# A first expert projection in three products of rounded parts, the split of its weights beside the heads, and a wait for the output moved

## The chip, the core and the metric

The kernel runs on one core of a Trainium2 chip. The metric is the device time of one execution in microseconds (us), the median of several runs. TensorE (PE) does the matrix products and has a row of its own for its weight loads (PEld); VectorE is DVE, ScalarE is ACT, GpSimd is POOL, and SyncE (SP) issues the transfers.

## What is computed

The input is x, 2 batches of 1024 tokens with 128 features, all in float32. A first half (modulated layer norm, attention with 16 heads of 64 over one shared key and value head, gated residual) is not touched by the change. The second half is, cut to what matters:

(attn is what 16 causal heads of 8 features give, wfull holds the weights of each token's best 2 of 8 experts)

```python
h = _rmsnorm(x, ln1_w)
...
x = x + jnp.einsum('bso,ho->bsh', attn, wo)
h = _rmsnorm(x, ln2_w).reshape(-1, HID)
logits = jnp.einsum('th,eh->te', h, gate_w)
...
for e in range(E):                   # E = 8, every expert for every token
    w1 = w13[e, :FFN]                # FFN = 256
    w3 = w13[e, FFN:]
    g = jax.nn.silu(h @ w1.T) * (h @ w3.T)
    out = out + jnp.einsum('tf,hf->th', g, w2[e]) * wfull[:, e:e + 1]
return x + out.reshape(B, S, HID)
```

## The kernel before

The program is written out by hand, engine by engine; nothing schedules it. Each engine runs its list in order and waits on semaphores (`wait_ge`); the order of each list is the order of the code.

The first 743 us are the layers up to the first attention's end (32 units, `UNITS`). Its scores are already made as products of rounded parts: the tiles QHL, KK and KL are of type float32r, a product of two such tiles is one instruction, and a score sums an upper, two mixed and a maximum term (L1271 to L1278).

Then come eight turns of the **heads** (`for J in range(HEADS)`, four for each batch), each in 12 steps (`FSTEPS`). In a step PE makes scores into SC (L1524, two buffers, `n % 2`), products for the row maxima into MX (L1326), which DVE reduces (L911, L914), and in every second step the weighted sums into PV (L1498). ACT takes the exponentials (L663) and, in step 6 of each turn, copies PV to OE (`sums2_out`, L650), which PE then turns into XP (`turn_out`, L1505). POOL masks (L409). The table BESIDE places single events of the layers ahead of the experts in a turn and step: the transposes of the normed rows ("h4", L1449 by way of L1151), their copy to HT by ACT with the norm's weight (L625), the router's eight products (L1453), whose result DVE copies (L1032). XP is one bank; `taken` waits until its last reader is through.

Last come the **experts**: a pass for each batch b over eight experts e. `up(e, t)` is one projection step, for one half c of the tokens and one half f of the 256 hidden values (t = 2c + f): two full float32 products of 128x128 weights (W13T) by 128x512 tokens (HT) into the two halves of SC[t % 2] (L1554, L1555). ACT takes silu of the first (L698), DVE multiplies it with the second into G (`gated`, in the trace under the helper's line L718). `down(e, c)` is eight products of 128x128 by W2T into MX (L1565), which DVE weighs and adds to ACC (`accumulate`). PE's list for one expert is

```python
up(e, 1)
later(e, 1)
up(e, 2)
down(e, 0)       # waits for gated(e, 1)
up(e, 3)
later(e, 3)
if e < E - 1:
    up(e + 1, 0)
down(e, 1)       # waits for gated(e, 3)
```

where `later` places the layers ahead of the experts of batch 1 into pass 0 (table LATER): four of 4 transposes each ("aot", "h4"), two of 4 products ("wo2") and the router's 8, seven in all. At the end of a pass DVE makes the result (`result`, three operations for each half of the tokens), SP writes it to memory (L303), and pass 1 clears ACC (L1082) after a wait for both of these transfers (L1081).

Of the kernel before, what the change touches and what calls it, by code (L numbers as in the profile page):

```python
# [5 lines left out]
F32 = mybir.dt.float32  # L6
# [7 lines left out]
NC = 2  # L14
# [43 lines left out]
for J in range(HEADS):  # L58
    BESIDE[J, 6] = [("out", J, 0)]
    if J:  # L60
# [5 lines left out]
        if J + 2 < HEADS:  # L66
# [3 lines left out]
         (3, 1): [("h4", 1, 0)], (3, 3): [("h4", 1, 1)], (4, 1): [("router", 1, 0)]}  # L70

STACK = {(0, 0): (1, 0), (0, 4): (1, 1), (0, 8): (2, 0)}
JOIN = {(0, 3): (0, 1), (0, 6): (1, 0), (0, 11): (1, 1)}
# [43 lines left out]
def build(nc, a_x, Wq, bq, Wk, bk, Wv, bv, Wo, bo, ln1, ln2, wqkv, wo, gate, w13, w2, cin, wmod, rope, out):  # L117
    with ExitStack() as ctx:
        def sb(name, shape, dt=F32):
            return ctx.enter_context(nc.sbuf_tensor(name, shape, dt))  # L120

        def ps(name, shape):
            return ctx.enter_context(nc.psum_tensor(name, shape, F32))

        def sem(name):
# [13 lines left out]
        wvs = sb("wvs", [128, DK])  # L139
        wos = sb("wos", [128, PAIRS, D])  # L140
        wqs = sb("wqs", [128, H * DK])
        bqs = sb("bqs", [128, PAIRS])
# [12 lines left out]
        ropes = sb("ropes", [128, NT, 2, HD])  # L155
        W13T = sb("W13T", [128, E, 2 * FFN])
        W2T = sb("W2T", [128, E, 2 * D])
# [63 lines left out]
        AO = [late[:, b, :].rearrange("p (t d) -> p t d", d=D) for b in range(B)]  # L221
        HT = [late[:, 2, :], late[:, 3, :]]
        KS = late[:, 3, :].rearrange("p (t g r) -> p t g r", t=NT, g=NG)
# [11 lines left out]
            ksz ks kT kTa kTd ktz kz1 qsj ta qta m2 m2red qsm tb qtb main2 exp2 tri2 pv2 ov ovt ao aoT aoTc  # L235
            wo2 h2b h4T h4Tc lg lgx lx rt wf up silu g down acc1 acc2 y out""".split()
        s = {n: sem("s_" + n) for n in names}
# [70 lines left out]
        def _(pool):  # L308
# [92 lines left out]
            for J in range(HEADS):  # L401
                for c in range(NC):
                    for kt in range(4 * c, 4 * c + 4):
                        pvi = 4 * c + kt
                        off, _ = rows(c, kt)
                        for hh in range(2):
                            pool.wait_ge(s["exp2"], J * ST2 + 2 * pvi + hh + 1)
                            blk = PX[pvi % 4][:, 2 * hh:2 * hh + 2, off:off + 128]
                            pool.affine_select(out=blk, in_=blk, compare_op=ALU.is_ge, fill=0.0, base=0,  # L409
                                               pattern=[[0, 2], [1, 128]], channel_multiplier=-1).then_inc(s["tri2"], 1)  # L410
                        if (J, pvi) == (0, 3):
                            rope_sum(4)
# [21 lines left out]
        def _(act):  # L434
# [174 lines left out]
            def beside(kind, n, c):  # L609
# [13 lines left out]
                if kind == "h4":  # L623
                    act.wait_ge(s["h4T"], 2 * n + c + 1)
                    act.activation(HT[n][:, c * CH:(c + 1) * CH], XP[:, :], ACT.Copy, scale=lns[:, 1:2]).then_inc(s["h4Tc"], 1)  # L625

# [25 lines left out]
            for J in range(HEADS):  # L652
                for step in range(FSTEPS):
# [11 lines left out]
                    for kind, n, c in BESIDE.get((J, step), []):  # L665
                        beside(kind, n, c)
                    if J and step == 2:
                        sums2_out(J - 1, 1)
# [44 lines left out]
        def _(dve):  # L713
# [298 lines left out]
            def beside(kind, n, c):  # L1012
# [13 lines left out]
                if kind == "wo2":  # L1026
                    own = half_of(c)
                    dve.wait_ge(s["wo2"], 2 * n + c + 1)
                    tt(H2[n][:, own, :], tiles(XP[:, :]), H2[n][:, own, :], ALU.add).then_inc(s["h2b"], 1)
                if kind == "router":  # L1030
                    dve.wait_ge(s["lg"], n + 1)
                    dve.tensor_copy(L8[:, :, :], XP[:, 0:NT * E].rearrange("p (t e) -> p t e", e=E)).then_inc(s["lgx"], 1)  # L1032
# [45 lines left out]
            for b in range(B):  # L1078
                dve.wait_ge(s["wf"], b + 1)
                if b:  # L1080
                    dve.wait_ge(s["out"], 16 * NC * b)  # L1081
                link(dve.memset(ACC[:, :, :], 0.0))  # L1082
# [7 lines left out]
                def accumulate(e, c):  # L1090
                    n = (b * E + e) * 2 + c
                    dve.wait_ge(s["down"], n + 1)
                    if n >= 2:
                        dve.wait_ge(s["acc2"], n - 1)
                    tt(TA[:, 4 * c:4 * c + 4, :], tiles(MX[:, c, :]),
                       WF[:, b, 4 * c:4 * c + 4, e:e + 1].to_broadcast([128, 4, D]), ALU.mult).then_inc(s["acc1"], 1)
# [37 lines left out]
        def _(pe):  # L1134
# [285 lines left out]
            def beside(kind, n, c):  # L1420
# [29 lines left out]
                if kind == "router":  # L1450
                    pe.wait_ge(s["h4Tc"], 2 * n + 2)
                    for t in range(NT):
                        ins = mm(XP[:, t * E:(t + 1) * E], HT[n][:, t * 128:(t + 1) * 128], gates[:, :], start=True, stop=True)  # L1453
                    ins.then_inc(s["lg"], 1)

            def taken(kind, n, c):
# [24 lines left out]
                if kind == "h4":  # L1481
                    pe.wait_ge(s["h4Tc"], 2 * n + c + 1)
                if kind == "router":
# [62 lines left out]
            for b in range(B):  # L1546
                def up(e, t):
                    n = (b * E + e) * 4 + t
                    if n >= 2:
                        pe.wait_ge(s["g"], n - 1)  # L1550
                    c, f = t // 2, t % 2
                    if b and n == b * E * 4:
                        pe.wait_ge(s["h4Tc"], 2 * b + 2)
                    mm(SC[:, t % 2, 0, :], W13T[:, e, f * 128:(f + 1) * 128], HT[b][:, c * CH:(c + 1) * CH], start=True, stop=True)  # L1554
                    mm(SC[:, t % 2, 1, :], W13T[:, e, FFN + f * 128:FFN + (f + 1) * 128], HT[b][:, c * CH:(c + 1) * CH],  # L1555
                       start=True, stop=True).then_inc(s["up"], 1)

# [69 lines left out]
```

## Time and profile before

| | |
|---|---|
| median of 3 runs | 1287.48 us (1284.69 to 1287.69) |
| the profiled execution | 1292.02 us, its span 1290.3 us |
| PE busy | 1194.4 us, 93% of the span |
| DVE, POOL, ACT busy | 786.5, 622.6, 600.8 us |
| mean granted clock of PE | 0.965 of full speed |
| heads | about 743 to 1097 us of the span |
| experts, pass 0 and pass 1 | from 1098 and from 1189 us to the end |

The profile is one execution, with every instruction's start and duration. Busy time is read with care: matmuls are pipelined, so a PE row's duration is longer than the distance to the next one, and it is the distance that counts. A figure in brackets behind a row is the idle time of the engine ahead of it, with what ended it.

### The profile page before, as it was taken

The numbers are of one execution on the slowest core, as the hardware profiler recorded it, in microseconds if no ns is written. First come the engines' busy times: TensorE is split into PE (matmuls) and PEld (weight loads), VectorE is DVE, ScalarE is ACT, GpSimd is POOL, SyncE is SP. The second block draws the span as 40 slices with busy tenths as digits, with TensorE's granted clock in tenths as the row PEclk, the third lists the DMA queues.
The fourth block names the chain that finished last, engine by engine and source line by source line (L and its number), as shares of the span: only waits on it lengthen the run. The fifth ranks groups of instructions, "written<-read, shape, count | busy, mean of one in ns | idle before, by whom it ended". The sixth has DMA issues, their size and how long they took to land.

```text
span 1290.3 us, 18160 instructions
## 1 busy us (share of the span) xinstructions
PE 1194.4 (93%) x6616; PEld 640.9 (50%) x6616; DVE 786.5 (61%) x1580; ACT 600.8 (47%) x874; POOL 622.6 (48%) x457
## 2 busy tenths in 40 slices
PE   5899999999999999999999778888999988999897
PEld 3445444455445454444445344454555543665564
DVE  6666666566665566555765466677676670456445
ACT  2255654445554455544465224455556556432121
POOL 1488878678977789777889410221112112000000
PEclk8799999999999999999999779999999999999899
DMA  5000000000000000000000000000000000000000
GB/s 187 1 2 1 2 1 1 1 2 1 1 1 1 1 2 1 1 1 1 1 1 1 1 0 1 1 1 1 1 2 1 2 1 1 2 1 9 9 1 17
DMA packets 9336, 8.35 MB, mean 6 GB/s; under 512 B 3104, under 2 KB 8736, under 8 KB 8992
## 3 DMA queue, kind: packets, MB, share of 16 engines
q1 hardware_dynamic: 9248, 7.19, 1.8%
q8 instruction: 53, 0.87, 0.3%
q14 instruction: 35, 0.29, 0.1%
HBM read 6.01 MB, written 1.05 MB: 5 GB/s over the span
## 4 chain that ended last, share of the span: by engine, by line
PE 82%; DVE 8%; issue 5%; ACT 3%; POOL 2%; DMA 1%; SPq 0%; ACTq 0%; DVEq 0%; POOLq 0%
PE SC L1278 18%; PE PV L1289 17%; PE MX L1326 6%; PE MX L1252 6%; PE PV L1498 5%; PE SC L1554 4%; PE MX L1565 4%; PE SC L1555 4%; PE SC L1524 4%; DVE M L914 3%; PE XP L1168 2%; PE XP L1296 2%; PE XP L1235 2%; POOL TS L395 2%; DVE MC L836 2%
## 5 line engine op out<-in xcount | busy, mean ns | idle before, releaser
L395 POOL TENSOR_TENSOR TS<-TS,P 128x1024 f32<-128x1024 f32 x192 | 456.9, 2380 | 84.7 <-ACT P L505 63.8
L836 DVE TENSOR_REDUCE MC<-MX 128x2 f32<-128x1024 f32 x246 | 301.3, 1225 | 167.9 <-PE MX L1252 165.9
L505 ACT ACTIVATE P<-SC 128x1024 f32<-128x1024 f32 x256 | 249.2, 1023 | 204.1 <-PE SC L1278 202.1
L1289 PE MATMUL PV<-P,V 128*64 128x512 f32 x1024 | 246.4, 602 | 0.0
L1278 PE MATMUL SC<-QHL,KK 64*128 64x512 f32 x1024 | 165.9, 402 | 0.0
L911 DVE CUSTOM_DVE_ANT_0 TS<-MX,tri 128x128 f32<-128x128 f32 (+3 forms) x256 | 119.7, 486 | 34.7 <-PE MX L1326 32.7
L409 POOL TENSOR_SCALAR_AFFINE_SELECT P<-P 128x256 f32<-128x256 f32 x64 | 26.0, 407 | 226.0 <-ACT P L663 226.0
L914 DVE TENSOR_REDUCE M<-MX 128x1 f32<-128x512 f32 x128 | 88.4, 691 | 70.1 <-PE MX L1326 67.3
L663 ACT ACTIVATE P<-SC 128x1024 f32<-128x1024 f32 (+1 forms) x96 | 87.0, 955 | 83.8 <-PE SC L1524 83.8
L1289 PEld LDWEIGHTS PV<-P,V 128*64 128x64 f32 x1024 | 64.9, 136 | 118.3 <-issue 90.4
L1252 PE MATMUL MX<-KK,QHL 64*128 64x512 f32 x492 | 112.8, 454 | 4.4 <-DVE MC L836 3.5
L1278 PEld LDWEIGHTS SC<-QHL,KK 64*128 64x128 f32 x1024 | 94.7, 187 | 42.9 <-issue 25.0
L392 POOL TENSOR_TENSOR TS<-P 128x1024 f32<-128x1024 f32 x32 | 75.7, 2365 | 67.8 <-ACT P L505 67.8
L1278 PE MATMUL SC<-QHL,KL 64*128 64x512 f32 x512 | 101.7, 393 | 0.0
L1278 PE MATMUL SC<-MWB,OM 64*128 64x512 f32 x512 | 101.4, 391 | 0.0
L698 ACT ACTIVATE P<-SC 128x512 f32<-128x512 f32 x64 | 38.2, 597 | 130.1 <-PE SC L1555 130.0
L1252 PEld LDWEIGHTS MX<-KK,QHL 64*128 64x128 f32 x492 | 46.9, 187 | 102.9 <-DVE MC L836 55.2
L1326 PE MATMUL MX<-QHL,QTA 128*128 128x512 f32 (+3 forms) x192 | 72.5, 438 | 26.9 <-DVE M L914 16.9
L718 DVE TENSOR_TENSOR P<-P,SC 128x512 f32<-128x512 f32 x64 | 43.8, 686 | 79.0 <-ACT P L698 78.9
L663 ACT ACTIVATE AT<-SC 128x512 f32<-128x512 f32 (+2 forms) x96 | 61.6, 670 | 61.4 <-PE SC L1524 60.7
L1554 PE MATMUL SC<-AT,W13T 128*128 128x512 f32 x128 | 66.7, 603 | 5.8 <-DVE P L718 5.8
L1565 PEld LDWEIGHTS MX<-W2T,P 128*128 128x128 f32 x512 | 62.0, 194 | 20.3 <-DVE P L718 16.8
(228 smaller groups left out, 1505.8 us busy)
## 6 DMA issues: line engine op xcount, KB each, us to landing
W13T<-in_L_ffn_w SPq DMA_DIRECT2D x1, 2048.0 KB, 8.9
X<-in_L_attn_x SPq DMA_DIRECT2D x2, 512.0 KB, 5.9
W2T<-in_L_ffn_w SPq DMA_DIRECT2D x1, 1024.0 KB, 10.0
MWB<-MR SPq DMA_DIRECT2D x64, 2.0 KB
out<-TS SPq DMA_DIRECT2D x4, 256.0 KB, 2.3
wqs<-in_L_attn_Wq SPq DMA_DIRECT2D x1, 512.0 KB, 4.1
wos<-in_L_attn_Wo SPq DMA_DIRECT2D x1, 512.0 KB, 6.1
AT<-in_L_wmod SPq DMA_DIRECT2D x1, 384.0 KB, 4.4
```

The lines of the kernel that those rows point to most:

```text
L395: pool.tensor_tensor(TS[:, U % 2, :], TS[:, U % 2, :], buf1(kt), ALU.add).then_inc(s["sum"], 1)
L505: act.activation(buf1(kt), SCW[:, kt % 2, :], ACT.Exp, scale=DK ** -0.5).then_inc(s["exp"], 1)
L663: act.activation(PX[step % 4][:, 2 * hh:2 * hh + 2, off:CH], SC[:, n % 2, :, off:CH], ACT.Exp, scale=HD ** -0.5).then_inc(s["exp2"], 1)
L836: dve.tensor_reduce(MC[:, i % 2, :, i // 2], place(T, i), AX_X, ALU.max).then_inc(s["mred"], 1)
L911: ins = dve.tensor_tensor_reduce(out=junk[:, n % 2, 0:w], in0=src, in1=tri[:, CH - w:CH], scale=1.0, scalar=-3.0e38, op0=ALU.add, op1=ALU. ...
L914: ins = dve.tensor_reduce(M2[:, t, g, 1:2], src, AX_X, ALU.max)
L1252: ins = mm(o[:, h, :], QH[T % QBUFS][own, t * 128:(t + 1) * 128], KK[b][own, kc * CH:(kc + 1) * CH], start=True, stop=True)
L1278: ins = mm(SC[:, kt % 2, h, :], k, q[own, :], start=(term == 0), stop=(term == 3))
L1289: ins = mm(PV[64 * h:64 * h + 64, :], V1[b][:, kt, :], buf1(kt)[:, h * CH:(h + 1) * CH], start=(kt == 0), stop=(kt == NT - 1))
L1326: mm(MX[:, n % 2, 0:w], QTA[:, t * 128:(t + 1) * 128], KT[J // HPG][g][:, k0:k0 + w], start=True, stop=True).then_inc(s["m2"], 1)
L1554: mm(SC[:, t % 2, 0, :], W13T[:, e, f * 128:(f + 1) * 128], HT[b][:, c * CH:(c + 1) * CH], start=True, stop=True)
L1565: ins = mm(MX[:, c, t * 128:(t + 1) * 128], G[:, c, f, t * 128:(t + 1) * 128], W2T[:, e, f * D:(f + 1) * D], start=(f == 0), stop=(f == 1))
```

## The change

The expert's first projection is written as three products of float32r tiles: upper weights by upper tokens, upper weights by lower tokens, lower weights by upper tokens. "Upper" is the value rounded to float32r, "lower" what is left of it. For this:

- ACT rounds W13T, expert by expert, into W13H (the place of QHL, which the heads of batch 1 do not use), in eight steps of the heads named by a new table SPLIT. POOL takes the difference into W13L, which lies in W13T's own place, two experts in each of the turns 4 to 7, after the mask of step 3.
- The copy of the tokens by ACT now rounds (HH), and DVE takes the lower part (HL) from the same bank XP, for both batches. What waited for the copy now waits for DVE's lower part (`h4L`).
- The router sums two full products, with HH and with HL, where it had one.
- The wait for the output's transfers moves from the clearing of ACC to the first write of TA, the tile that these transfers read, in expert 0 of pass 1.

The core of the diff, in the order of the file: tables and tiles, POOL's list, ACT's two places in the heads, DVE's three places, and PE's router, the bank XP after "h4", and `up`. `over` lays a second tile over the place of one that is used no more.

```diff
+SPLIT = {(4, 0): 0, (4, 2): 1, (4, 6): 2, (4, 9): 3, (5, 7): 4, (5, 10): 5, (6, 2): 6, (6, 6): 7}
...
-        wos = sb("wos", [128, PAIRS, D])
-        wqs = sb("wqs", [128, H * DK])
+        wos, h4lo = over("wos", [128, PAIRS, D], "h4lo", [128, S])
+        wqs, h4hi = over("wqs", [128, H * DK], "h4hi", [128, S])
...
-        W13T = sb("W13T", [128, E, 2 * FFN])
+        W13T, W13L = over("W13T", [128, E, 2 * FFN], "W13L", [128, E, 2 * FFN])
...
-        HT = [late[:, 2, :], late[:, 3, :]]
+        W13H = QHL
+        HH = [h4hi[:, :], KK[0][:, :]]
+        HL = [h4lo[:, :], KL[0][:, :]]
...
+                        if J >= HPG and pvi == 3:
+                            for e in (2 * J - 8, 2 * J - 7):
+                                pool.wait_ge(s["wh"], e + 1)
+                                pool.tensor_tensor(W13L[:, e, :], W13T[:, e, :], W13H[:, e, :].bitcast(F32),
+                                                   ALU.subtract).then_inc(s["wl"], 1)
...
-                    act.activation(HT[n][:, c * CH:(c + 1) * CH], XP[:, :], ACT.Copy, scale=lns[:, 1:2]).then_inc(s["h4Tc"], 1)
+                    act.activation(HH[n][:, c * CH:(c + 1) * CH], XP[:, :], ACT.Copy, scale=lns[:, 1:2]).then_inc(s["h4Tc"], 1)
...
                     for kind, n, c in BESIDE.get((J, step), []):
                         beside(kind, n, c)
+                    if (J, step) in SPLIT:
+                        e = SPLIT[J, step]
+                        act.wait_ge(s["rawld"], 32)
+                        act.activation(W13H[:, e, :], W13T[:, e, :], ACT.Copy).then_inc(s["wh"], 1)
                     if J and step == 2:
                         sums2_out(J - 1, 1)
...
+                if kind == "h4":
+                    own = slice(c * CH, (c + 1) * CH)
+                    dve.wait_ge(s["h4Tc"], 2 * n + c + 1)
+                    dve.scalar_tensor_tensor(out=HL[n][:, own], in0=XP[:, :], scalar=lns[:, 1:2], in1=HH[n][:, own].bitcast(F32),
+                                             op0=ALU.mult, op1=ALU.subtract).then_inc(s["h4L"], 1)
...
                 dve.wait_ge(s["wf"], b + 1)
-                if b:
-                    dve.wait_ge(s["out"], 16 * NC * b)
                 link(dve.memset(ACC[:, :, :], 0.0))
...
+                    if b and e == 0:
+                        dve.wait_ge(s["out"], 16 * NC)
                     tt(TA[:, 4 * c:4 * c + 4, :], tiles(MX[:, c, :]),
...
-                        ins = mm(XP[:, t * E:(t + 1) * E], HT[n][:, t * 128:(t + 1) * 128], gates[:, :], start=True, stop=True)
+                        for h in (HH[n], HL[n]):
+                            ins = mm(XP[:, t * E:(t + 1) * E], h[:, t * 128:(t + 1) * 128].bitcast(F32), gates[:, :],
+                                     start=(h is HH[n]), stop=(h is not HH[n]))
...
-                    pe.wait_ge(s["h4Tc"], 2 * n + c + 1)
+                    pe.wait_ge(s["h4L"], 2 * n + c + 1)
...
-                    mm(SC[:, t % 2, 0, :], W13T[:, e, f * 128:(f + 1) * 128], HT[b][:, c * CH:(c + 1) * CH], start=True, stop=True)
-                    mm(SC[:, t % 2, 1, :], W13T[:, e, FFN + f * 128:FFN + (f + 1) * 128], HT[b][:, c * CH:(c + 1) * CH],
-                       start=True, stop=True).then_inc(s["up"], 1)
+                    if b == 0 and t == 0:
+                        pe.wait_ge(s["wl"], e + 1)
+                    tok = slice(c * CH, (c + 1) * CH)
+                    for k in range(2):
+                        col = slice(k * FFN + f * 128, k * FFN + (f + 1) * 128)
+                        o = SC[:, t % 2, k, :]
+                        mm(o, W13H[:, e, col], HH[b][:, tok], start=True, stop=False)
+                        mm(o, W13H[:, e, col], HL[b][:, tok], start=False, stop=False)
+                        ins = mm(o, W13L[:, e, col], HH[b][:, tok], start=False, stop=True)
+                    ins.then_inc(s["up"], 1)
```

Three places of the engines' lists, as the two programs have them. The first is PE's list in expert 0 of pass 0, from `up(0, 2)` over `down(0, 0)` to `up(0, 3)`. AT is HT before, QHL is W13H, h4hi and h4lo are HH and HL, and s_g is what `gated` signals. Before:

```order
L1554 MATMUL SC<-AT,W13T 128x512 [waits s_g]
L1555 MATMUL SC<-AT,W13T 128x512
L1565 MATMUL MX<-W2T,P 128x128 [waits s_g]
L1565 MATMUL MX<-W2T,P 128x128 x7
L1554 MATMUL SC<-AT,W13T 128x512 [waits s_g]
```

With the change:

```order
L1587 MATMUL SC<-h4hi,QHL 128x512 [waits s_g]
L1588 MATMUL SC<-h4lo,QHL 128x512
L1589 MATMUL SC<-h4hi,W13L 128x512
L1587 MATMUL SC<-h4hi,QHL 128x512
L1588 MATMUL SC<-h4lo,QHL 128x512
L1589 MATMUL SC<-h4hi,W13L 128x512
L1599 MATMUL MX<-W2T,P 128x128 [waits s_g]
L1599 MATMUL MX<-W2T,P 128x128 x7
L1587 MATMUL SC<-h4hi,QHL 128x512 [waits s_g]
```

Each full product has become three; which steps wait for `gated` has stayed.

The second is ACT's list in turn 4 of the heads, step 6: the exponentials of that step (into AT), the copy of PV to OE, and the exponentials of the next two steps. Before:

```order
L663 ACTIVATE AT<-SC 128x1024 [waits s_pv2,s_main2] x2
L650 ACTIVATE OE<-PV 128x512 [waits s_ovt,s_pv2]
L663 ACTIVATE AT<-SC 128x1024 [waits s_pv2,s_main2] x2
L663 ACTIVATE P<-SC 128x1024 [waits s_pv2,s_main2] x2
L538 ACTIVATE QTA<-XP 128x512 [waits s_ta]
```

With the change:

```order
L679 ACTIVATE AT<-SC 128x1024 [waits s_pv2,s_main2] x2
L686 ACTIVATE QHL<-W13T 128x512 [waits s_rawld]
L666 ACTIVATE OE<-PV 128x512 [waits s_ovt,s_pv2]
L679 ACTIVATE AT<-SC 128x1024 [waits s_pv2,s_main2] x2
L679 ACTIVATE P<-SC 128x1024 [waits s_pv2,s_main2] x2
```

The rounding of one expert's weights stands ahead of the copy to OE here, and so it does in turn 6.

The third is DVE's list from the end of pass 0 into pass 1: the last operation of the result (X is its residual), the clearing of ACC (TS holds TA and ACC), the first four gated products, and expert 0's first weighing. Before:

```order
L718 TENSOR_TENSOR TS<-TS,X 128x512 [waits s_one]
L1082 MEMSET TS 128x1024 [waits s_out,s_wf]
L718 TENSOR_TENSOR P<-P,SC 128x512 [waits s_silu,s_one]
L718 TENSOR_TENSOR P<-P,SC 128x512 [waits s_silu] x3
L718 TENSOR_TENSOR TS<-MX,WF 128x512 [waits s_acc2,s_down]
```

With the change:

```order
L738 TENSOR_TENSOR TS<-TS,X 128x512 [waits s_one]
L1105 MEMSET TS 128x1024 [waits s_wf]
L738 TENSOR_TENSOR P<-P,SC 128x512 [waits s_silu,s_one]
L738 TENSOR_TENSOR P<-P,SC 128x512 [waits s_silu] x3
L738 TENSOR_TENSOR TS<-MX,WF 128x512 [waits s_out,s_acc2,s_down]
```

The wait for the transfers (s_out) has gone from the clearing to the weighing, five operations later.

## Rows read from the trace of the kernel before

**Rows 1.** Busy time by stretch (us, PE, PEld, DVE, ACT, POOL, granted clock, DMA).

```profile
1040.00:1060.00 20.00, 17.82 (x102) 9.68 (x103) 13.75 (x45) 11.46 (x15) 1.62 (x4) 1.00 0.00 1
...
1140.00:1185.00 45.00, 45.00 (x216) 28.68 (x214) 25.09 (x66) 12.95 (x20) 0.00 (x0) 1.00 0.00 1
1185.00:1204.00 19.00, 11.77 (x44) 6.95 (x43) 10.30 (x15) 2.39 (x4) 0.00 (x0) 0.82 0.10 28
```

**Rows 2.** Timeline, one expert of pass 1 (start us, us, engine, line [idle before]).

```profile
1205.97 1.02 PE L1554 MATMUL SC<-AT,W13T 128*128 128x512 f32 x2
...
1206.17 0.60 ACT L698 ACTIVATE P<-SC 128x512 f32<-128x512 f32 x1 [3.55 <-PE SC L1555]
...
1206.80 0.69 DVE L718 TENSOR_TENSOR P<-P,SC 128x512 f32<-128x512 f32 x1 [3.46 <-ACT P L698]
...
1207.54 1.90 PEld L1565 LDWEIGHTS MX<-W2T,P 128*128 128x128 f32 x16 [0.52 <-DVE P L718]
1207.69 1.95 PE L1565 MATMUL MX<-W2T,P 128*128 128x128 f32 x16
...
1209.47 1.02 PE L1554 MATMUL SC<-AT,W13T 128*128 128x512 f32 x2
...
1214.69 1.02 PE L1554 MATMUL SC<-AT,W13T 128*128 128x512 f32 x2
```

**Rows 3.** The chain of waits in the last turn: four products of rounded tiles (L1524).

```profile
1082.94 0.93 PE SC L1524 x4
```

**Rows 4.** Timeline, PE: two such products right after a wait, and the next work.

```profile
1077.52 0.73 PE L1524 MATMUL SC<-QTS,KL 128*128 128x512 f32 x2 [0.18 <-ACT P L663]
1078.18 0.42 PE L1498 MATMUL PV<-AT,V 128*32 128x256 f32 x4
```

**Rows 5.** Timeline from pass 0 to pass 1 (SPq: issue to landing).

```profile
1190.38 3.89 SPq L303 DMA_DIRECT2D out<-TS  x2
...
1196.52 0.91 DVE L1082 MEMSET TS<- 128x1024 f32 x1 [2.66 <-DMA out<-TS]
1197.46 1.28 DVE L718 TENSOR_TENSOR P<-P,SC 128x512 f32<-128x512 f32 x2
1198.21 2.07 PE L1554 MATMUL SC<-AT,W13T 128*128 128x512 f32 x2 [5.82 <-DVE P L718]
```

**Rows 6.** Busy time by stretch around the two falls of the clock, columns as in rows 1.

```profile
1081.00:1082.00 1.00, 0.00 (x0) 0.00 (x0) 0.00 (x0) 1.00 (x2) 0.00 (x0) 1.00 0.00 0
...
1083.00:1084.00 1.00, 1.00 (x8) 0.57 (x10) 0.53 (x2) 0.56 (x1) 0.00 (x0) 0.87 0.00 0
...
1087.00:1088.00 1.00, 1.00 (x7) 0.62 (x4) 0.00 (x0) 0.00 (x0) 0.00 (x0) 0.92 0.00 0
...
1203.00:1204.00 1.00, 1.00 (x10) 1.00 (x9) 0.34 (x1) 0.00 (x0) 0.00 (x0) 0.90 0.00 0
```

**Rows 7.** Timeline, turn 5, step 9: the router.

```profile
1015.68 1.85 PE L1453 MATMUL XP<-gates,AT 128*128 128x8 f32 x16
...
1017.46 1.92 PE L1498 MATMUL PV<-AT,V 128*32 128x512 f32 x16
```

**Rows 8.** Timeline, turn 4, step 6: the copy to OE and its reader.

```profile
962.87 0.60 ACT L650 ACTIVATE OE<-PV 128x512 f32<-128x512 f32 x1
...
963.62 0.63 PE L1505 MATMUL XP<-ident,OE 128*128 128x128 f32 x4 [0.88 <-ACT OE L650]
```

**Rows 9.** Timeline, turn 5, steps 5 and 6: the copy of the tokens and DVE's next work.

```profile
1002.25 0.69 ACT L625 ACTIVATE AT<-XP,lns 128x512 f32<-128x512 f32 x1
...
1003.04 0.69 DVE L914 TENSOR_REDUCE M<-MX 128x1 f32<-128x512 f32 x1 [1.30 <-PE MX L1326]
```

**Rows 10.** Timeline: DVE taking a lower part in the first attention.

```profile
507.58 0.75 DVE L828 SCALAR_TENSOR_TENSOR QHL<-XP,bqs,QHL 128x512 fp32r<-128x512 f32 x1 [0.55 <-ACT QHL L513]
```

**Rows 11.** The page's groups: POOL, one operation of two inputs.

```profile
L395 POOL TENSOR_TENSOR TS<-TS,P 128x1024 f32<-128x1024 f32 x192 | 456.9, 2380 | 84.7 <-ACT P L505 63.8
```

**Rows 12.** Timeline, turn 4: POOL's next mask after those of step 3.

```profile
970.99 0.41 POOL L409 TENSOR_SCALAR_AFFINE_SELECT P<-P 128x256 f32<-128x256 f32 x1 [18.89 <-ACT P L663]
```

More of the change, by code:

```diff
@@ L120, in sb, with over @@
             return ctx.enter_context(nc.sbuf_tensor(name, shape, dt))
+        def over(name, shape, upper, wide):
+            with nc.sbuf_tensor(name, shape, F32) as x:
+                pass
+            return x, sb(upper, wide, F32R)
         def ps(name, shape):
@@ L235, in build @@
             ksz ks kT kTa kTd ktz kz1 qsj ta qta m2 m2red qsm tb qtb main2 exp2 tri2 pv2 ov ovt ao aoT aoTc
-            wo2 h2b h4T h4Tc lg lgx lx rt wf up silu g down acc1 acc2 y out""".split()
+            wo2 h2b h4T h4Tc h4L wh wl lg lgx lx rt wf up silu g down acc1 acc2 y out""".split()
         s = {n: sem("s_" + n) for n in names}
@@ L1450, in beside @@
                 if kind == "router":
-                    pe.wait_ge(s["h4Tc"], 2 * n + 2)
+                    pe.wait_ge(s["h4L"], 2 * n + 2)
                     for t in range(NT):
-                        ins = mm(XP[:, t * E:(t + 1) * E], HT[n][:, t * 128:(t + 1) * 128], gates[:, :], start=True, stop=True)
+                        for h in (HH[n], HL[n]):
+                            ins = mm(XP[:, t * E:(t + 1) * E], h[:, t * 128:(t + 1) * 128].bitcast(F32), gates[:, :],
+                                     start=(h is HH[n]), stop=(h is not HH[n]))
                     ins.then_inc(s["lg"], 1)
@@ L1551, in up @@
                     c, f = t // 2, t % 2
-                    if b and n == b * E * 4:
-                        pe.wait_ge(s["h4Tc"], 2 * b + 2)
-                    mm(SC[:, t % 2, 0, :], W13T[:, e, f * 128:(f + 1) * 128], HT[b][:, c * CH:(c + 1) * CH], start=True, stop=True)
-                    mm(SC[:, t % 2, 1, :], W13T[:, e, FFN + f * 128:FFN + (f + 1) * 128], HT[b][:, c * CH:(c + 1) * CH],
-                       start=True, stop=True).then_inc(s["up"], 1)
+                    if n % (E * 4) == 0:
+                        pe.wait_ge(s["h4L"], 2 * b + 2)
+                    if b == 0 and t == 0:
[8 more added lines that the diff above has]
+                    ins.then_inc(s["up"], 1)
                 def down(e, c):
```

## The prediction

> **What bounds the kernel now.** I read the busy times by stretch first [rows 1]. In the experts PE is busy for all of the time (45.00 of 45.00 us from 1140 on), at a granted clock of 1.00; in the heads it is busy for 17.82 of 20 us. So the experts are bound by PE, and time taken from its list is gained there until another chain is longer. Which one, the timeline of one expert tells [rows 2]. A projection step takes from 1205.97 to 1207.69, 1.72 us for two full products, so 0.86 for one (which shows as two instructions, x2, each with a weight load). A down step takes from 1207.69 to 1209.47, 1.78. Two projection steps and a down step follow each other in 5.22 us (1209.47 to 1214.69): 1.72 + 1.72 + 1.78, no gap. An expert is two such halves, 10.44, and there are 16 experts in the two passes.
>
> The same rows hold a second chain, from the first projection step of a half to its down step. That step ends at 1205.97; silu starts 0.20 later and takes 0.60; `gated` starts at 1206.80, takes 0.69 and ends at 1207.49; the weight load of the down step follows at 1207.54. The load is marked as having waited for DVE, and if PE were free, the first product could start a load's spacing later (16 products in 1.78, so 0.11), at 1207.65. That is 1.68 us after the step's end. Now the second projection step, 1.72, covers it with 0.04 to spare. **A projection step cannot fall below 1.68 for its full gain: what is cut from the second step of a half turns into a wait for `gated`.**
>
> **A, the products.** Six products of rounded tiles take the place of two full ones. The trace has that form in the heads: 128 rows, 128x512, four in a row in 0.93 [rows 3], so 0.2325 each. The bounds are 0.215 below, a quarter of a full product [rows 2], and 0.33 above, what two of them take each right after a wait (1077.52 to 1078.18) [rows 4]. I take 0.2325, since the six stand in an unbroken row as those four did. A step is then 1.40, 0.32 less. Of a half, the first step gives 0.32 and the second only 0.04: from the first step's start to the down step's it is 1.40 + 1.68 = 3.08, before 3.44. That is 0.36 in each of 32 halves, 11.5 us, and not the 20.5 of 64 steps. Pass 0 opens with one more step ahead of all that (0.32). Sum 11.8. PE then stands idle for 0.28 in each half.
>
> **B, what stands between the two steps of a half.** The seven events that `later` puts into pass 0 stand just in this idle time; each now costs 0.28 less, 2.0 in all. The router there sums two products instead of one: its eight products took 1.78 (1015.68 to 1017.46) in the heads [rows 7], so 1.8 more. Sum +0.2. DVE's two lower parts in this pass come right after `gated`, at 0.75 [rows 10], while PE makes the next step.
>
> **C, between the passes.** ACC's clearing waited 2.66 for the output's transfer; then came its 0.91, `gated`, and PE, which had been idle for 5.82 [rows 5]. The clearing now follows the result at once: 2.7 gained. The moved wait stands behind four gated products and a down step, over 5 us later, and the transfers take 3.89 from the first issue to the last landing [rows 5]: nothing waits there, and nothing is queued behind it but DVE's own list. If the transfer were late, 2.7 would be the most to come back. PE's idle time becomes 5.82 - 2.66 + 0.68 (two shorter steps ahead of it) = 3.8.
>
> **D, the clock.** After that stop PE ran at 0.50, 1.2 GHz, until about 1203.2 [rows 6]: 5.0 us at half speed, 2.5 lost. A shorter stop around 1081, of some 2 us, was followed by 0.50 from 1083.7 to 1087.2 [rows 6], 3.4 us, 1.7 lost. So I expect the clock to fall after 3.8 us of idle as well, and take 1.7: a gain of 0.8, with 2.5 (no fall) and -0.9 (6.8 us at half speed, twice the shorter fall) as ends.
>
> **E, the heads.** The router of batch 0 costs the same 1.8 more here, on a PE that has nothing to wait for (its next work follows at 1017.46) [rows 7]. Eight roundings on ACT, 0.60 each as ACT's other copies of that size [rows 2, 8], lie in ACT's idle time where the next exponential waits for PE; not so in step 6 of turns 4 and 6. There the rounding stands ahead of the copy to OE, for which PE already waits 0.88 [rows 8]: 0.6 each, 1.2. DVE's lower part in turn 5 starts when ACT's copy ends, at 1002.94, takes 0.75, and so puts off the maximum of 1003.04 by 0.7 [rows 9, 10]; PE waits for that maximum a step later: 0.6. Its second one falls into idle time. POOL's eight differences take half of 2.38 each [rows 11], two at a time, and POOL idles for 18.89 behind step 3 [rows 12]: nothing. Were that cover gone, 2.4 a turn would stand ahead of a mask. Sum 3.6; the ends are 1.8 (router alone) and 7.2 (every rounding in the open).
>
> **Sum:** 11.8 + 0.2 + 2.7 + 0.8 - 3.6 = **11.9 us faster**. The profiled execution, 1292.0, lies 4.5 above the median of the three runs, 1287.5; the sum is worked out on its rows and gives 1280.1 for it, and 1275.6 for the median.
>
> **A rule weighed.** The heads show PE with small gaps in every step, and the clock stayed at 1.00 there [rows 1]. After the change the experts get such gaps, 0.28 in each half. By the rows this costs nothing beyond A.
> The Trainium skill ("TensorE: Matmul & The Clock Gate", "A second HAM failure mode: psum-queue depth-cycling") tells of a kernel in which small idles of TensorE between groups of matmuls made its clock swing between its two levels. By that rule the experts would be slower than before; the trace does not bear it out in the heads.
>
> **The rivals.**
> 1. *PE stays the bound.* If the chain to the down step got shorter with the steps, all steps would count but the two that lie ahead of the stop: 62 x 0.32 = 19.8 instead of 11.8 + 2.0. Then 17.9 faster, 1269.6. For it: PE is the only full engine. Against it: every link of the 1.68 is a duration that the change doesn't touch [rows 2].
> 2. *Weight loads in the open: slower.* Three products need three loads where a full one kept two. If each product took 0.33 as after a wait [rows 4], a step would be 1.98, over the chain, and PE would bind again: 64 x 0.26 = 16.6, and 1.8 + 3.6 from B and E, less 3.5 from C and D: 18.5 slower, 1306. The point that decides is 0.28 for a product, at which a step is 1.69. Against it are the four in 0.93 [rows 3].
> 3. *The clock swings in the experts: slower.* PE's work for an expert, 4 x 1.40 + 2 x 1.78 = 9.2, would take 18.3 at half speed instead of 9.7 with its gaps, 8.6 more. It takes 1.4 of 16 experts at half speed to lose the gain; four would give 22 slower, 1310. Against it: rows 1, as above.
> 4. *The heads take more.* All eight roundings in the open: 8.3 faster, 1279.2. For it: ACT feeds PE through two buffers of SC. Against it: the gaps before its work.
> 5. *It doesn't do what it says:* if the products ran as full ones after all, a step would be 6 x 0.86. Every tile has the type of those in rows 3, so hardly.
>
> **How the numbers follow.** A measurement of this kernel can tell about 0.3% from no change, 3.9 us, so faster means below 1283.6. My forecast has a chance of 0.68, rival 1 0.12, rival 4 0.11, rival 2 0.05, rival 3 0.03, rival 5 0.01. The forecast's own range is 1270 to 1281: 3.5 less with products of 0.215, 3.6 more from the heads, 1.7 either way from the clock, not all at once. Rival 1 and rival 4 lie in it or at its edge; I go to 1268.5 and 1281.5, which leaves out the slower cases (0.09) and about as much at the ends. Faster: 0.91 of the cases, less 0.05 for their tail within 0.3%, so 0.86; same 0.05; slower 0.09.
>
> **What would show it.** A: six products in 1.40, an expert of pass 1 in 9.72, and the down step's load waiting for DVE with PE idle for about 0.3. B: two routers of 3.6. C: the clearing right behind the result, PE's stop at 3.8, and no wait of the weighing on the transfer. D: a granted clock of 0.50 for some 3 us behind the stop. E: 1.5 us of waits for OE in step 6 of turns 4 and 6, and a start of the experts 3.6 later. Wrong would be an expert of under 9.3 us (rival 1) or over 10.4 (rival 2), a clock below 1.00 within a pass (rival 3), or heads that grow by over 5 us (rival 4).

## The result, and the profile after

The changed kernel takes 1283.21 us (median of 20 runs, 1277.81 to 1287.54), the kernel before 1287.47 (median of 20, 1284.69 to 1289.17). The ratio is 0.9962, 95% interval 0.995 to 0.9974: some 4.9 us faster by the ratio and 4.3 by the medians, where 11.9 and a median of 1275.6 were forecast. The times of the changed kernel lie in two groups, ten of the twenty from 1277.81 to 1281.85 and ten from 1284.58 to 1287.54; those of the kernel before do not. The profiled execution, 1286.17, belongs to the upper group; an execution of the lower group was caught later (1279.86, run x9 below), and the two together show most of the answer.

The top of the page of after:

```profile
span 1284.2 us, 18507 instructions
```

**The experts came out as forecast.** Timeline of after, half an expert in pass 1, to be held against [rows 2] (start us, us, engine, line, [idle before]):

```profile
1203.63 0.48 PE L1587 MATMUL SC<-KK,QHL 128*128 128x512 f32 x1
1203.95 0.39 PE L1588 MATMUL SC<-KL,QHL 128*128 128x512 f32 x1
1204.18 0.39 PE L1589 MATMUL SC<-KK,W13L 128*128 128x512 f32 x1
...
1205.09 0.39 PE L1587 MATMUL SC<-KK,QHL 128*128 128x512 f32 x1
...
1205.28 0.60 ACT L718 ACTIVATE P<-SC 128x512 f32<-128x512 f32 x1 [2.77 <-PE SC L1589]
...
1205.91 0.69 DVE L738 TENSOR_TENSOR P<-P,SC 128x512 f32<-128x512 f32 x1 [2.69 <-ACT P L718]
...
1206.22 0.39 PE L1589 MATMUL SC<-KK,W13L 128*128 128x512 f32 x1
...
1206.66 1.86 PEld L1599 LDWEIGHTS MX<-W2T,P 128*128 128x128 f32 x16 [0.47 <-DVE P L738]
1206.66 2.05 PE L1599 MATMUL MX<-W2T,P 128*128 128x128 f32 x16
...
1208.46 0.47 PE L1587 MATMUL SC<-KK,QHL 128*128 128x512 f32 x1
...
1211.50 1.64 PEld L1599 LDWEIGHTS MX<-W2T,P 128*128 128x128 f32 x14 [0.45 <-DVE P L738]
```

The products start 0.23 apart, the second of a half 0.32 behind the first. From one down step to the next it is 1211.50 - 1206.66 = 4.84, an expert 9.7 (forecast 9.72; before 10.44), and the weight load of the down step is marked as waiting for DVE: the chain over silu and `gated`, not PE, sets the half. Before it PE has nothing to do for some 0.2 (the last product starts at 1206.22, and another 0.23 later would be 1206.45).

**The heads and the router did not.** Timeline of after, PE only, at the places where stretches begin: the reader of OE in step 6 of turn 4, the router of batch 0, the first projection step, the router of batch 1, the first step of pass 1:

```profile
962.89 0.74 PE L1532 MATMUL XP<-ident,OE 128*128 128x128 f32 x4 [1.38 <-ACT OE L666]
...
1016.17 0.28 PE L1479 MATMUL XP<-gates,h4hi 128*128 128x8 f32 x2
1016.31 0.37 PE L1479 MATMUL XP<-gates,h4lo 128*128 128x8 f32 x2
...
1020.44 0.57 PE L1479 MATMUL XP<-gates,h4hi 128*128 128x8 f32 x2
1020.87 0.57 PE L1479 MATMUL XP<-gates,h4lo 128*128 128x8 f32 x2
1021.37 3.56 PE L1525 MATMUL PV<-AT,V 128*32 128x512 f32 x16
...
1104.08 0.48 PE L1587 MATMUL SC<-h4hi,QHL 128*128 128x512 f32 x1
...
1147.96 0.29 PE L1479 MATMUL XP<-gates,KK 128*128 128x8 f32 x2
...
1151.87 0.77 PE L1587 MATMUL SC<-h4hi,QHL 128*128 128x512 f32 x1
...
1198.95 0.79 PE L1587 MATMUL SC<-KK,QHL 128*128 128x512 f32 x1 [4.02 <-DVE P L738]
```

The same timeline of the kernel before gives the one row that its groups lack, the first projection step:

```profile
1098.13 1.02 PE L1554 MATMUL SC<-AT,W13T 128*128 128x512 f32 x2
```

The router took 5.20 us in the heads (1016.17 to 1021.37; before 1.78 [rows 7]; forecast 3.6). A product is two instructions (x2); at first the next one starts 0.23 later (1016.31 to 1016.54), at the end 0.43 (1020.44 to 1020.87). The work behind it, 1.92 long in the kernel before, is 3.56 long. The busy time by stretch of after says why (the column behind POOL's is the granted clock):

```profile
1017.00:1018.00 1.00, 1.00 (x11) 1.00 (x10) 0.12 (x2) 0.00 (x0) 0.00 (x0) 0.94 0.00 0
1018.00:1019.00 1.00, 1.00 (x7) 1.00 (x6) 0.00 (x0) 0.00 (x0) 0.00 (x0) 0.50 0.00 0
...
1024.00:1025.00 1.00, 1.00 (x9) 0.15 (x2) 0.00 (x0) 0.00 (x0) 0.00 (x0) 0.65 0.00 0
...
1151.00:1152.00 1.00, 1.00 (x7) 1.00 (x6) 0.00 (x0) 0.00 (x0) 0.00 (x0) 0.50 0.00 0
1157.00:1158.00 1.00, 1.00 (x7) 1.00 (x7) 0.96 (x14) 0.00 (x0) 0.00 (x0) 0.59 0.00 0
```

From 1017.9 on the clock is at 0.50, 1.2 GHz, for 6.8 us, and again for 6.8 us from 1151.0, inside pass 0, on a PE that was busy all the time. Ahead of the fall it had done nothing but the router's products of 8 columns, since 1016.17 in the heads and since 1147.96 in pass 0.

The same places in the lower group (x9, the changed kernel again):

```profile
963.10 0.63 PE L1532 MATMUL XP<-ident,OE 128*128 128x128 f32 x4 [1.38 <-ACT OE L666]
...
1015.38 0.28 PE L1479 MATMUL XP<-gates,h4hi 128*128 128x8 f32 x2
...
1018.95 3.32 PE L1525 MATMUL PV<-AT,V 128*32 128x512 f32 x16
...
1100.05 0.47 PE L1587 MATMUL SC<-h4hi,QHL 128*128 128x512 f32 x1
...
1143.93 0.28 PE L1479 MATMUL XP<-gates,KK 128*128 128x8 f32 x2
...
1147.42 0.48 PE L1587 MATMUL SC<-h4hi,QHL 128*128 128x512 f32 x1
...
1191.72 0.79 PE L1587 MATMUL SC<-KK,QHL 128*128 128x512 f32 x1 [4.02 <-DVE P L738]
```

At the full clock the router takes 3.57 and 3.49 us, which is the 3.6 of the forecast. Here the clock fell for 3.4 us behind the first router and not at all behind the second. The change of each stretch against the profiled execution of before (its bounds: [rows 8], 1098.13 above, [rows 5], and the span of 1290.3):

| stretch | before, us | after | x9 | forecast |
|---|---|---|---|---|
| start to OE's reader, (4, 6) | 963.62 | -0.73 | -0.52 | +0.6 (E) |
| from there to the first projection step | 134.51 | +6.68 | +2.44 | +3.0 (E) |
| from there to pass 1's first step | 100.08 | -5.21 | -8.41 | -8.9 (A, B, C) |
| pass 1 to the end | 92.09 | -6.84 | -5.91 | -6.6 (A, D) |
| sum | 1290.3 | -6.10 | -12.4 | -11.9 |

That x9 comes so near to the forecast is in part luck. It lacks the fall of 3.4 us near 1085 that the profiled execution of before has, and which no term of the forecast touched: from OE's reader there to the first projection step it takes 14.11 (1085.94 to 1100.05), before 15.81 (1082.32 to 1098.13), so 1.7 less. The fall behind its first router costs about as much, 1.4 (3.32 for 1.92).

### The profile page after: what moved, and what is told of

Its sections match the earlier page's. It is cut to its first block, busy times and chain, and to the rows that moved or that the text cites. A ratio compares the mean times of both kernels' runs of the same rounds, so it can differ in the third digit from the quotient of the medians.

```text
span 1284.2 us, 18507 instructions
## 1 busy us (share of the span) xinstructions
PE 1187.1 (92%) x6776; PEld 670.9 (52%) x6776; DVE 788.6 (61%) x1584; ACT 605.0 (47%) x882; POOL 632.5 (49%) x465
## 4 chain that ended last, share of the span: by engine, by line
PE 79%; DVE 8%; issue 5%; ACT 4%; POOL 3%; DMA 0%; SPq 0%; ACTq 0%; DVEq 0%; POOLq 0%
PE SC L1303 18%; PE PV L1314 17%; PE MX L1351 6%; PE MX L1277 6%; PE PV L1525 6%; PE MX L1599 4%; PE SC L1551 4%; POOL TS L406 3%; DVE M L934 3%; PE XP L1260 2%; PE XP L1193 2%; PE XP L1321 2%; PE SC L1587 2%; PE SC L1589 2%; PE SC L1588 2%
## 5 line engine op out<-in xcount | busy, mean ns | idle before, releaser
L1599 PE MATMUL MX<-W2T,P 128*128 128x128 f32 x512 | 66.4, 284 | 3.4 <-DVE P L738 2.8
## 6 DMA issues: line engine op xcount, KB each, us to landing
W2T<-in_L_ffn_w SPq DMA_DIRECT2D x1, 1024.0 KB, 10.2
```

Source lines behind the costliest of these rows:

```text
L1599: ins = mm(MX[:, c, t * 128:(t + 1) * 128], G[:, c, f, t * 128:(t + 1) * 128], W2T[:, e, f * D:(f + 1) * D], start=(f == 0), stop=(f == 1))
```

## The experiments

The theory: the second product of the router costs more than its own 1.8 us, because behind the longer run of 8-column products PE's clock falls; A, C and D hold. The rivals: the loss comes from the roundings and lower parts in the heads (E), or from falls that have nothing to do with the change. The ratios are against runs of the kernel before on the same chip (medians 1287.69 for x0 to x3, 1287.38 for x4 to x7, one run of 1286.82 for x8 and x9). The column from OE's reader is the span less the start of OE's reader in step 6 of turn 4, so that what lies ahead drops out: it varies by 5 us between executions (that reader starts between 958.69 and 963.91), and of all edits only the moved rounding of turn 4 in x4 and x7 acts there. The last four columns are the microseconds at a granted clock of 0.50 behind the first router, behind the second, from step 6 of turn 4 on, and around the reader of OE near 1085. These five columns come from the one profiled execution of each run, which need not lie at the median: that of x3 took 1278.24, its fastest, that of x4 1282.86, its slowest.

| run | median us | ratio, 95% | from OE's reader | router 1 | router 2 | (4, 6) | near 1085 |
|---|---|---|---|---|---|---|---|
| before | 1287.47 | | 326.7 | 0 | 0 | 0 | 3.4 |
| after | 1283.21 | 0.995 to 0.9974 | 321.3 | 6.8 | 6.8 | 3.4 | 3.4 |
| x0, after again | 1285.04 | 0.9947 to 0.9984 | 321.4 | 6.8 | 6.8 | 3.4 | 3.4 |
| x8, after again | 1287.12 | one run | 321.3 | 6.8 | 6.8 | 3.4 | 3.4 |
| x9, after again | 1279.86 | one run | 314.8 | 3.4 | 0 | 0 | 0 |
| x1, before, router twice | 1295.16 | 1.0051 to 1.0079 | 331.2 | 3.4 | 3.4 | 0 | 0 |
| x2, router once | 1275.58 | 0.9898 to 0.993 | 311.4 | 3.4 | 0 | 3.4 | 0 |
| x3, router in halves | 1283.04 | 0.9954 to 0.998 | 317.4 | 6.8 | 0 | 0 | 0 |
| x4, rounding later | 1277.50 | 0.9907 to 0.9937 | 317.1 | 6.8 | 0 | 0 | 3.4 |
| x5, wait at clearing | 1281.78 | 0.9944 to 0.9975 | 321.0 | 3.4 | 3.4 | 0 | 3.4 |
| x6, down step later | 1275.50 | 0.9881 to 0.9924 | 311.8 | 6.8 | 3.4 | 3.4 | 3.4 |
| x7, all three | 1264.27 | 0.9809 to 0.9836 | 300.0 | 0 | 0 | 0 | 0 |

**x0_again**: the changed kernel, no edit.

> The changed kernel as it is, for a second profile. Its 20 times fall into two groups, about 1278.5 and about 1285. Theory 1 (the clock falls behind the router's doubled products): an execution of about 1278 shows the granted clock at 1.00 behind at least one of the two routers, where the first profile has 0.50 for 6.8 us each; one of about 1285 shows both falls. Theory 2 (the heads lose through the new waits, and falls of the clock come anywhere): an execution of about 1278 has the same falls behind both routers and is shorter elsewhere.

Four of its twelve times lie in the lower group (1275.65 to 1279.96), eight in the upper one; the profile shows the falls of after at the same places. So the two groups are no matter of one set of runs.

**x1_before_router_twice**: the kernel before, each of the router's products made twice.

```diff
-  ins = mm(XP[:, t * E:(t + 1) * E], HT[n][...], gates[:, :], start=True, stop=True)
+  for again in range(2):
+      ins = mm(XP[:, t * E:(t + 1) * E], HT[n][...], gates[:, :], start=True, stop=True)
```

> The kernel before with each of the router's products made twice (the second overwrites the first with the same value), nothing else. Theory 1: its own 1.8 us twice, and behind each router a granted clock of 0.50 for 3.4 or 6.8 us, which loses 1.7 to 3.3 more each: 7 to 10 us slower than before, 1294 to 1298, or in two groups with 1291 as the lower. Theory 2: 3.6 us slower in one group, 1291, with the clock at 1.00 behind both routers.

7.5 us slower than before, and the fastest of its six times 5.7 slower. Timeline, PE:

```profile
1012.92 3.70 PE L1454 MATMUL XP<-gates,AT 128*128 128x8 f32 x32
1016.56 3.49 PE L1499 MATMUL PV<-AT,V 128*32 128x512 f32 x16
```

The products take 3.64 instead of 1.78, twice, so 3.7 of the 7.5 are their own time. The other 3.8 fit the clock, which falls for 3.4 us behind both routers, some 1.7 lost each, in a kernel whose experts and roundings are those of before. The profiled execution (1293.74, one of the three lower times) does not show the whole 7.5 behind OE's reader, but 4.5, as it lacks the fall near 1085.

**x2_router_once**: after, with the sum of upper and lower part made by POOL, which has the time, and one product of it per tile. The router's input is then the full one again.

```diff
+  HF = [late[:, 2, :], late[:, 3, :]]
+  def full(n):  # POOL, behind DVE's lower part
...
+          pool.tensor_tensor(HF[n][:, own], HH[n][:, own].bitcast(F32), HL[n][:, own].bitcast(F32), ALU.add)
...
+  if (J, pvi) == (5, 3):
+      full(0)
...
+  full(1)
...
-  for h in (HH[n], HL[n]):
-      ins = mm(XP[...], h[...].bitcast(F32), gates[:, :], start=(h is HH[n]), stop=(h is not HH[n]))
+  ins = mm(XP[...], HF[n][:, t * 128:(t + 1) * 128], gates[:, :], start=True, stop=True)
```

> The changed kernel with one router product per tile of tokens again: POOL adds upper and lower part into the place of the old full copy (four additions of 128x512, about 1.2 us each, off PE's path), and the router reads that. Theory 1: both falls behind the routers go, and 3.6 us with them: 1275 to 1277 in one group, 10 us less than the first profile. Theory 2: 3.6 us less, a median near 1279.6, and two groups as before.

Timeline, PE, at the first router:

```profile
1014.67 1.85 PE L1489 MATMUL XP<-gates,AT 128*128 128x8 f32 x16
1016.45 3.44 PE L1534 MATMUL PV<-AT,V 128*32 128x512 f32 x16
```

7.6 below the median of after, of which 2 x 1.8 = 3.6 is the products' own time. About 4 is left for the clock, which is at half speed for 3.4 us behind the two routers in this profile and for 13.6 in that of after. One thing did not fit: those 3.4 us stand behind the first router, with one product per tile, where before had none.

**x3_router_in_halves**: after, the router's products in two groups of half the tiles, other work between them (`route(n, half)` makes the products of four tiles; `route(n, 0)` stands where the router stood, `route(0, 1)` behind the weighted sums that follow, `route(1, 1)` behind expert 4's third projection step).

```diff
+  if (J, pvi) == (5, 6):
+      route(0, 1)
...
+  if (b, e) == (0, 4):
+      route(1, 1)
```

> The changed kernel with the same 16 router products for each batch, but in two runs of 8 with dense work between them: in the heads four groups of weighted sums' products, in the experts a projection step of six products. Theory 1: the long run of 8-column products is what lets the clock fall, so neither router is followed by 0.50, and the time is that of the faster group, 1278 to 1280. Theory 2: no change, 1283 in two groups.

No gain in the median (1283.04). In the heads the clock fell in the middle of the second half:

```profile
1014.67 0.40 PE L1482 MATMUL XP<-gates,h4lo 128*128 128x8 f32 x2
1014.93 0.58 PE L1482 MATMUL XP<-gates,h4hi 128*128 128x8 f32 x2
```

1.0 us of wider products between the halves did not keep it up. So an unbroken run of all sixteen is not needed for a fall; what in the doubled products brings it is not shown. (In pass 0, with 1.5 us between the halves, the clock stayed up; but so it did in x9, unhalved.)

**x4_rounding_later**: after, two of ACT's roundings one step later.

```diff
-SPLIT = {(4, 0): 0, (4, 2): 1, (4, 6): 2, (4, 9): 3, (5, 7): 4, (5, 10): 5, (6, 2): 6, (6, 6): 7}
+SPLIT = {(4, 0): 0, (4, 2): 1, (4, 7): 2, (4, 9): 3, (5, 7): 4, (5, 10): 5, (6, 2): 6, (6, 7): 7}
```

> The changed kernel with two of ScalarE's eight roundings put one step later: those of step 6 in turns 4 and 6 go into step 7, so that they no longer stand ahead of the copy to OE for which TensorE waits. Theory 1 (term E of the prediction: each such rounding costs its 0.6 us, and the longer stop behind it at 962 is what lets the clock fall there for 3.4 us, 1.7 us lost): the wait for OE in step 6 of turn 4 goes from about 1.5 back to 0.9 us, the clock stays at 1.00 there, and the time is 1.2 to 2.9 us below that of the changed kernel, some 1281. Theory 2 (the rounding only moves: in step 7 it stands ahead of an exponential that TensorE waits for just as much): the same 0.6 us show a step later, and the time stays, 1283.

```profile
963.81 0.63 PE L1532 MATMUL XP<-ident,OE 128*128 128x128 f32 x4 [0.87 <-ACT OE L666]
```

The wait is back at 0.87, in turn 6 too, and the clock stays up at both places. The next step is no longer than in after (from its sums to the next transposes 7.1 in both), so the rounding is hidden there: the first theory, by the trace. The median is lower by 5.7, more than either theory gave; its four times are three from 1275.87 to 1277.61 and one of 1282.86, a spread wider than the expected effect, so the medians can't price this edit.

**x5_wait_at_clearing**: after, the wait back ahead of the clearing.

```diff
+  if b:
+      dve.wait_ge(s["out"], 16 * NC * b)
   link(dve.memset(ACC[:, :, :], 0.0))
...
-  if b and e == 0:
-      dve.wait_ge(s["out"], 16 * NC)
```

> The changed kernel with the wait for the output's transfer put back ahead of the clearing of ACC; the rest as changed. Theory 1 (terms C and D): the clearing waits for the transfer again, some 2.7 us, TensorE's stop between the passes is 6.5 us in place of 4.0, and behind it the clock is at 0.50 for about 5 to 6.8 us in place of 3.4: 2.7 us for the stop and 0.8 to 1.7 for the clock, so 3.5 to 4.4 us above the changed kernel, about 1287. Theory 2 (the transfer is hidden anyway, since the shorter steps ahead changed when its buffers fill): stop 4.0, no difference.

Timeline, DVE and PE:

```profile
1191.37 0.91 DVE L1107 MEMSET TS<- 128x1024 f32 x1 [2.67 <-DMA out<-TS]
...
1193.06 0.79 PE L1587 MATMUL SC<-KK,QHL 128*128 128x512 f32 x1 [6.51 <-DVE P L738]
...
1199.05 0.47 PE L1587 MATMUL SC<-KK,QHL 128*128 128x512 f32 x1
```

The stop is 6.51, as the first theory said, against 4.02 in after. From the last operation of the result on DVE (1188.01) to the second half's first step it is 11.04, in after 7.22 (1196.41 to 1203.63) and in x9 8.10: the moved wait is worth 2.9 to 3.8, clock and all (forecast 3.5, C and D together). The median does not show it (1281.78, below after): in its profile the falls behind the routers are 3.4 instead of 6.8, and the one at (4, 6) is missing.

**x6_down_step_later**: after, each down step put behind another projection step, in two halves of 8 instructions that stand between the next steps, and DVE's `accumulate(e, 1)` behind `gated(e + 1, 1)`.

```diff
+  if e:
+      down(e - 1, 1, 0)
   up(e, 1)
   later(e, 1)
+  if e:
+      down(e - 1, 1, 1)
   up(e, 2)
-  down(e, 0)
+  down(e, 0, 0)
   up(e, 3)
   later(e, 3)
+  down(e, 0, 1)
   if e < E - 1:
       up(e + 1, 0)
-  down(e, 1)
...
+down(E - 1, 1, 0)
+down(E - 1, 1, 1)
```

> The changed kernel with each down step put one projection step later and cut in two halves of four products, which stand between the next half's projection steps; VectorE's accumulation moves with it. Nothing is left out. Theory 1 (term A: the chain of 1.68 us from the first projection step of a half to its down step bounds the half, and TensorE idles 0.28 us in each): the chain gets another step to hide behind, TensorE is the bound again, an expert takes 4 x 1.40 + 2 x 1.78 = 9.16 us in place of 9.70, 8.6 us less over 16 experts; what stands between the steps in pass 0 (events and router) no longer falls into idle time and costs up to 2 of them: some 6.5 us below the changed kernel, about 1277. Theory 2 (the products' own spacing bounds the experts, or the weight loads of more, shorter groups come into the open): an expert stays at 9.7 us or grows, time 1283 or more. Theory 3 (with no idle time between the steps VectorE or the buffers of the products' sums become the bound): an expert between 9.16 and 9.7 with waits of TensorE for VectorE.

Timeline, PE, one half of an expert:

```profile
1203.04 1.05 PE L1602 MATMUL MX<-W2T,P 128*128 128x128 f32 x8
1203.85 0.48 PE L1589 MATMUL SC<-KK,QHL 128*128 128x512 f32 x1
...
1205.31 1.05 PE L1602 MATMUL MX<-W2T,P 128*128 128x128 f32 x8
...
1207.58 1.05 PE L1602 MATMUL MX<-W2T,P 128*128 128x128 f32 x8
```

A half takes 1207.58 - 1203.04 = 4.54, an expert 9.08 in place of 9.7, and no wait stands in it. The median is 7.7 below after (the first theory gave 6.5); some 1.7 of it may be the shorter fall behind the second router in its profile, 3.4 for 6.8. The chain was the bound of the changed kernel, and with another step to hide behind PE is the bound again.

**x7_all_three**: the edits of x2, x4 and x6 together.

> Three edits of the changed kernel together: the router makes one product per tile from the sum of upper and lower part, which GpSimd adds up (as in the run with the router once), the two roundings stand a step later, and the down steps are put later in halves. Nothing is left out. If each theory's gain holds and they add up: 7.6 (router once, measured) + 1.2 to 2.9 (roundings) + 6.5 (down steps) = 15.3 to 17 us below the changed kernel, 1266 to 1268, and so below the kernel before by 19.5 to 21.5. If only the router's gain holds: about 1275.6, as measured for that alone.

1264.27, ratio 0.9822: 23 us below before and 19 below after, more than the 15.3 to 17 that were added up. From step 6 of turn 4 to the end of pass 0 nothing is at half speed, and behind its stop pass 1 runs without a gap:

```profile
1014.54 1.85 PE L1491 MATMUL XP<-gates,AT 128*128 128x8 f32 x16
1016.32 1.92 PE L1536 MATMUL PV<-AT,V 128*32 128x512 f32 x16
...
1190.00:1250.00 60.00, 60.00 (x370) 53.18 (x370) 35.17 (x53) 15.72 (x27) 0.00 (x0) 1.00 0.00 1
```

**x8_again_look_2** and **x9_again_look_3**: the changed kernel, one profiled execution each, to see what its two groups differ by.

> The changed kernel once more, one look. Its 32 times lie in two groups, about 1278 and about 1285, and both profiles so far come from the upper one. Theory 1 (the groups differ by how the clock falls behind the router): a profile near 1285 shows 0.50 for 6.8 us behind both routers again; one near 1278 shows one of these missing or 3.4 us long, and TensorE's list is as long as before at the clock 1.00. Theory 2 (the groups differ elsewhere, in the attention ahead of the heads): a profile near 1278 has the same falls behind the routers and its gain before 960.

> As the look before: near 1285 the same two falls of 6.8 us behind the routers, near 1278 one of them missing or shorter by theory 1, the same two by theory 2.

x8 (1287.12) has the falls of after, x9 (1279.86) is told above. Both read OE in step 6 of turn 4 later than after does, at 963.91 and 963.10, so the attention is not where they differ; from there to the end x9 is 6.5 shorter, and its half-speed time behind the two routers is 3.4 us instead of 13.6. Theory 1, with the falls at (4, 6) and near 1085 as further parts.

## Why the prediction was wrong

**The step that failed** is the price of the router in B and E: "its eight products took 1.78 ..., so 1.8 more", on a PE that has nothing to wait for. The 1.8 is right for the products (3.57 and 3.49 at the full clock). What was missed is what follows: behind the longer run the clock falls. In the profiled execution that cost the heads 1.6 more for the router itself (5.20 for 3.57) and 1.6 for the work behind it (3.56 for 1.92), and pass 0 another 3.2 (the difference of after and x9 in its stretch): 6.4 on top of the 3.6 of the sum. x1 shows such falls in the kernel before, x2 takes 10.2 of the 13.6 us at half speed away. The prediction asked only what stops and small gaps of PE do to the clock [rows 1, 6]; that a PE busy without a gap could lose it was in none of its cases.

**A held**, with two small errors that cancel: 9.7 an expert, 0.23 a product, the down step waiting for DVE. The first step of a half takes 1.46 instead of 1.40 (1203.63 to 1205.09), and the chain from there to the down step 1.57 instead of 1.68 (to 1206.66), since the down step's first product starts with its weight load and not a load's spacing behind it. Rival 1, PE as the bound, fell for the reason given against it, and x6 is what it looks like when that reason is taken away. Rival 2 fell: no load is in the open.

**B's gain held**: four transposes lengthen their half of an expert by 0.44 before (5.66 from 1137.84 to 1143.50, less 5.22) and by 0.18 in x9 (5.02 from 1135.72 to 1140.74, less 4.84), 0.26 less where 0.28 was forecast. Without a fall, the stretch from the first projection step to pass 1 gave 8.4 of the forecast 8.9 (x9).

**C held**: the clearing follows the result at once,

```profile
1197.27 0.91 DVE L1105 MEMSET TS<- 128x1024 f32 x1 [0.16 <-issue]
```

PE's stop is 4.02 (forecast 3.8), and nothing waits for the transfer behind it. **D held within its ends**: in after the clock is at half speed for 3.4 us, the value taken. In x9 it is for 6.8 us, but some 1.7 of them lie in the stop. PE works at half speed from 1191.72 to 1196.8, where this row of x9 has the clock rise, 5.1 us against 5.0 before, so D gains nothing there:

```profile
1196.00:1197.00 1.00, 1.00 (x7) 1.00 (x7) 0.00 (x0) 0.00 (x0) 0.00 (x0) 0.59 0.00 0
```

**E's smaller terms** were off both ways. The roundings of step 6 lengthen the wait for OE from 0.88 to 1.38, 0.5 each and not 0.6; but behind the longer wait of turn 4 the clock fell for 3.4 us in after, x0, x8, x2 and x6, and not in x3, x5 and x9. In after that costs 1.0: from OE's reader to the weighted sums it takes 4.69 (962.89 to 967.58), before 3.66 (963.62 to 967.28). The lower part in turn 5, priced at 0.6, cost nothing. Timeline of after, PE:

```profile
1004.67 0.73 PE L1351 MATMUL MX<-KK,QTA 128*128 128x512 f32 x2 [0.79 <-DVE M L934]
1005.69 0.63 PE L1532 MATMUL XP<-ident,OE 128*128 128x128 f32 x4 [0.29 <-ACT OE L666]
```

and of before:

```profile
1003.78 0.72 PE L1326 MATMUL MX<-KK,QTA 128*128 128x512 f32 x2 [0.20 <-DVE M L914]
1005.39 0.63 PE L1505 MATMUL XP<-ident,OE 128*128 128x128 f32 x4 [0.89 <-ACT OE L650]
```

PE waits 0.6 longer for the late maximum and then 0.6 less for OE. Rival 4 named the heads as the place and was wrong on the cause: from OE's reader to the experts they grew by 6.7 in after, of which the router and the work behind it are 5.1 (5.20 + 3.56 for 1.78 + 1.92), the fall behind OE's reader 1.0 and the rounding in turn 6 0.5.

**Rival 3** had the right mechanism at the wrong place. The small gaps of the experts (forecast 0.28 in each half, some 0.2 by the starts) did nothing; pass 1 of after in one row:

```profile
1215.00:1260.00 45.00, 44.61 (x259) 36.42 (x257) 26.00 (x39) 11.36 (x20) 0.00 (x0) 1.00 0.00 1
```

The Trainium skill ("TensorE: Matmul & The Clock Gate", "A second HAM failure mode: psum-queue depth-cycling") tells of small idles that make the clock swing; the trace does not agree for gaps of this size, since the granted clock is 1.00 over these 45 us. But a clock below 1.00 within a pass, the sign that the prediction set for this rival, is there, behind the router.

**From the profile to the median.** The sum was made on the profiled execution of before, which lies 4.5 above its median. Its mean granted clock is 0.965; of the nine runs of before beside x4 to x7 seven show 0.971, one 0.965. So it held more half-speed time than a usual run. The lower group of after is 8.9 below the median of before (median of its ten runs 1278.6), and x9 12.4 below the profiled one in span. Where a usual run of before is shorter was not seen, as only the one was profiled; so the 3.0 by which the lower group, too, misses the forecast median of 1275.6 are not placed.

**What stays open:** why one execution of the same instructions has a fall and the next has none. x9 stands for the lower group with some doubt: its mean granted clock is 0.964, that of the ten lower runs 0.967 to 0.971. Where the clock fell between 895 and 904, ahead of turn 4 (x3, x5, x7, x9), it did not fall at (4, 6), with the same wait, 1.38 or 1.39, in three of them; behind the like wait in turn 6 it fell in x3 alone. The Trainium skill ("TensorE: Matmul & The Clock Gate", "What's actually happening") says that the number of matmuls at the lower clock when a kernel starts varies from run to run of one kernel; the runs here show the like within a kernel, with 3.4 or 6.8 us behind the same router. Nor was it tried whether wider router products alone, at the same number, would keep the clock up.

## What to carry to other kernels

Price a product twice: by its time, and by what the clock does behind it. Here 1.8 us more of products with 8 columns cost 1.4 to 3.3 us more by the clock, so an upper and a lower part that feed a narrow product are better added up first on an idle engine. When cheaper products uncover a chain of other engines, moving the consumer back by one more step of PE's work gives back the rest (9.7 to 9.08 an expert).

## What was not expected of the hardware

PE's clock fell to 0.50 while PE was busy without a gap, within or right behind the router's 128x8 products, in all eight profiles with two products per tile at the first router (after, x0, x8, x9, x3, x4, x5, x6) and in x1; with one product per tile it fell there in one of three (x2, not before and x7). Behind the second router it fell in six of the nine (not in x3, x4, x9) and in none of the three. Each fall lasted 3.4 or 6.8 us. The experts of pass 1, products of 128 and 512 columns, run for 60 us without a gap at 1.00 in x7.
